# A transformer layer on eight cores: a mended opening, two more tiles transposed by TensorE, and scores written bank by bank

## The chip, the cores and the metric

The kernel runs on the 8 cores of one Trainium2 chip. Each core computes one sequence of the batch with the same program and its own activations; no core talks to another. The metric is device microseconds of the slowest core. "Core 2" below is the core that the profile page shows, the slowest of its execution.

## The reference

Each core holds x of 2048 rows (tokens) by 1024 columns. Layer norms have no scale or bias.

```python
xl = _layernorm(x)                       # eps 1e-5
kv = xl @ W.T;  K, V = kv[..., :d], kv[..., d:]
scores = jnp.einsum('bqd,bkd->bqk', xl, K) + mask      # causal
x = x + xl + jnp.einsum('bqk,bkd->bqd', jax.nn.softmax(scores, axis=-1), V)
xr = _layernorm(x).reshape(b, t, RAILS, RAIL_W)
y = jnp.einsum('btri,hrij->bthrj', xr, rail_maker)
z = jnp.einsum('bthrj,hrkj->bthrk', y, rail_up_proj)
x = x + jax.nn.gelu(z.reshape(b, t, -1), approximate=False) @ w_cproj.T
```

The last product has a contraction length of 16384 and is most of the work.

## The kernel before

Everything is placed and ordered by hand: SBUF is one arena, PSUM is one tensor `PS` of 8 banks of 512 float32 columns, every engine has one program (`tensor_program`, `vector_program`, `scalar_program`, `gpsimd_program`, `sync_program`), and semaphores are the only link between them. A name such as `v_lnTe` is a semaphore; its first letter is the engine that raises it (`p` TensorE, `v` VectorE, `a` ScalarE, `g` GpSimd, `d` a DMA). An engine never passes an instruction that waits. A "tile" is 128 of the 2048 rows; there are 16.

**Opening.** For each tile q: SyncE loads `x_t[:, q]`; VectorE takes the statistics (`v_norm1`); ScalarE makes the reciprocal deviation and the shift with small instructions and then writes the normed tile as bf16 (`xlroll`, four slots); the tile is transposed into `xl_fm`, tiles below `NP` by TensorE (`t_norm_transpose`, then VectorE's copy `v_norm_out`), the others by a DMA from SyncE's queue; and TensorE multiplies it with the value weights (`t_values`, 16 matmuls for each tile, two for each of the 8 chunks `c`). The weights `wv_bf` arrive in 8 DMAs from GpSimd's queue, and SyncE holds back the loads of tiles 3 to 6 until chunks 0, 2, 4 and 6 have landed. Results leave PSUM through `a_values_out` (ScalarE) and `v_values_out` (VectorE). `t_busy(n)` issues n matmuls of 128 columns whose results nobody reads.

**Keys.** `t_keys(th, j, bk)` makes 128 feature rows of the keys for one half `th` of the tokens: 16 matmuls into two banks, which ScalarE copies out (`a_keys_out`). Groups of the second half are spread between the first scores.

**Attention.** For q = 0..15, TensorE runs `t_scores(q)` (8 contraction chunks by up to four banks, from bank 0), then a key group while there is one, then `t_prob_values(q - 2)` in banks 4 and 5 or 6 and 7. VectorE adds the mask and takes the row maximum of q, ScalarE writes the exponentials (`a_exp_rows`), SyncE transposes them by DMA. `t_scores(q)` waits for the exponentials of q - 1, since both lie in the same banks.

**Second layer.** `t_rails` makes the hidden activations, ScalarE's Gelu writes them, and the last product is done as seven smaller products for each block (`t_p1` to `t_p7`, Strassen's scheme), 128 blocks in all, each product 4 matmuls into bank 0, 1, 2 or 3 and added by VectorE into `x_t` or `U` (`v_drain`). The last block has an order of its own; GpSimd adds `U` to `x_t`, and SyncE stores.

## Time and profile before

| | us |
|---|---|
| median of 3 runs | 1099.0 |
| lowest, highest | 1098.72, 1226.85 |
| the profiled execution | 1099.52 |
| its span on core 2, the slowest | 1097.8 |
| its spans on the 8 cores | 1093.2 to 1097.8 |
| TensorE busy on core 2 | 1078.9 (98% of the span) |

The span runs from the first to the last instruction of a core; some 1.7 us of the execution's own time lie outside it. A busy TensorE is not one at its peak: a matmul that runs at half the clock also counts as busy.

### The profile page before, as it was taken

To read this page: it belongs to the slowest core of one execution; us is meant where nothing else is said; L and a number is where in the kernel's file an instruction comes from. 1 tells how busy PE (TensorE), PEld (TensorE's weight loads), DVE (VectorE), ACT (ScalarE), POOL (GpSimd) and SP (SyncE) were. 2 spreads that over 40 slices of the span, in tenths; PEclk is the share of its full clock that TensorE was granted. 3 is DMA by queue.
4 is the path that set the end of the run, shared out by engine and by line. 5 is a ranking of instruction groups with operands and counts; after the bars stand their busy time and mean duration, and the time that the engine had idled before them with its cause. 6 is when DMAs were issued, how large, how long until landed. Compare 5 with 4: busy or idle time off the path is not lost.

```text
span 1097.8 us, 17671 instructions; the slowest of 8 cores (1093.2 to 1097.8 us)
## 1 busy us (share of the span) xinstructions
PE 1078.9 (98%) x5396; PEld 471.4 (43%) x5396; DVE 785.9 (72%) x1208; ACT 478.7 (44%) x620; POOL 438.9 (40%) x461
## 2 busy tenths in 40 slices
PE   7999999999999999999999999999999999999998
PEld 4434444444444444444444444444444444444443
DVE  3730255448887877888777878788878878887876
ACT  3723332226544444444444444444444444444442
POOL 3420011043644352616262625343443526161655
PEclk9999999999999999999999999999999999999999
DMA  9954024374540505040504042231405040505034
GB/s 191 248 79 78 13 42 73 62 114 85 87 70 8 78 1 77 1 78 1 78 1 78 12 66 29 50 44 34 68 11 77 2 78 1 77 1 78 1 125 183
DMA packets 68168, 67.99 MB, mean 62 GB/s; under 512 B 44144, under 2 KB 44144, under 8 KB 67824
## 3 DMA queue, kind: packets, MB, share of 16 engines
q0 software_dynamic: 21024, 39.86, 23.4%
q1 hardware_dynamic: 47056, 27.01, 9.9%
q8 instruction: 50, 0.82, 0.3%
q14 instruction: 38, 0.31, 0.1%
HBM read 88.08 MB, written 8.39 MB: 88 GB/s over the span
## 4 chain that ended last, share of the span: by engine, by line
PE 94%; DMA 2%; issue 1%; DVE 1%; ACT 1%; POOLq 0%; POOL 0%; SPq 0%; DVEq 0%; ACTq 0%
PE PS L555 71%; PE PS L495 5%; PE PS L480 5%; PE PS L523 5%; PE PS L464 4%; PE PS L547 4%; DMA x_t<-x 1%; DMA xl_fm<-xlroll 1%; DVE negmax L802 0%; PE PS L446 0%; DVE x_t L736 0%; ACT vt L908 0%; PE PS L510 0%; POOLq L947 0%; ACT xlroll L836 0%
## 5 line engine op out<-in xcount | busy, mean ns | idle before, releaser
L736 DVE TENSOR_TENSOR x_t<-PS,x_t 128x512 f32<-128x512 f32 x640 | 439.7, 688 | 162.4 <-PE PS L555 160.1
L943 ACT ACTIVATE h<-PS 128x2048 bf16<-128x2048 f32 x128 | 240.2, 1877 | 187.3 <-PE PS L547 187.3
L555 PE MATMUL PS<-T,h 128*128 128x512 bf16 x1024 | 263.5, 380 | 0.0
L312 POOL TENSOR_TENSOR T<-wlo 128x512 bf16<-128x512 bf16 x64 | 72.4, 1158 | 293.0 <-DVE S L774 284.7
L312 POOL TENSOR_TENSOR T<-whi,T 128x512 bf16<-128x512 bf16 x120 | 139.0, 1189 | 54.8 <-DVE S L774 52.6
L904 ACT COPY x_t<-PS 128x512 f32<-128x512 f32 x128 | 74.6, 583 | 188.5 <-PE PS L555 188.5
L555 PEld LDWEIGHTS PS<-T,h 128*128 128x128 bf16 x1024 | 95.1, 98 | 120.2 <-issue 14.0
L555 PE MATMUL PS<-whi,S 128*128 128x512 bf16 x512 | 131.3, 379 | 1.3 <-DVE x_t L736 1.0
L555 PE MATMUL PS<-whi,h 128*128 128x512 bf16 x512 | 132.1, 380 | 0.2 <-ACT PS L900 0.2
L555 PE MATMUL PS<-T,S 128*128 128x512 bf16 x512 | 131.4, 379 | 0.1
L555 PE MATMUL PS<-wlo,h 128*128 128x512 bf16 x512 | 131.4, 379 | 0.0
L555 PE MATMUL PS<-wlo,S 128*128 128x512 bf16 x512 | 131.4, 379 | 0.0
L900 ACT COPY PS<-x_t 128x512 f32<-128x512 f32 x128 | 75.7, 591 | 79.9 <-DVE x_t L736 79.9
L736 DVE TENSOR_TENSOR U<-PS,U 128x512 f32<-128x512 f32 x120 | 81.7, 681 | 0.6 <-PE PS L555 0.6
L312 POOL TENSOR_TENSOR wlo<-whi,wlo 128x512 bf16<-128x512 bf16 x64 | 78.4, 1255 | 4.7 <-DMA whi<-wcT 2.2
L555 PEld LDWEIGHTS PS<-whi,S 128*128 128x128 bf16 x512 | 48.4, 97 | 65.5 <-issue 13.4
L555 PEld LDWEIGHTS PS<-T,S 128*128 128x128 bf16 x512 | 49.9, 98 | 61.2 <-issue 1.7
L555 PEld LDWEIGHTS PS<-wlo,h 128*128 128x128 bf16 x512 | 50.1, 98 | 60.4
L555 PEld LDWEIGHTS PS<-wlo,S 128*128 128x128 bf16 x512 | 50.0, 98 | 60.4 <-issue 0.2
L295 POOL TENSOR_SCALAR xlroll<-x_t,rstd,nmr 128x1024 bf16<-128x1024 f32 x15 | 18.7, 1251 | 134.1 <-ACT nmr L935 134.1
L555 PEld LDWEIGHTS PS<-whi,h 128*128 128x128 bf16 x512 | 45.0, 98 | 60.1 <-issue 14.3
L464 PE MATMUL PS<-wv_bf,xl_fm 128*128 128x512 bf16 x256 | 60.5, 393 | 6.2 <-DVE xl_fm L789 3.7
(83 smaller groups left out, 945.6 us busy)
## 6 DMA issues: line engine op xcount, KB each, us to landing
wlo<-wcT POOLq DMA_DIRECT2D x64, 256.0 KB, 7.3
...
```

The source lines that it names most:

```text
L295: e.tensor_scalar(out=xl2(q), in0=x_t[:, q, :], scalar1=rstd[:, q:q + 1], scalar2=nmr[:, q:q + 1], op0=ALU.mult, op1=ALU.add).then_inc(g_x ...
L312: i = e.tensor_tensor(out=out[:, z, :], in0=a[:, z, :], in1=b[:, z, :], op=ALU.subtract)
L464: i = e.matmul(PS[:, po + eh * 512: po + eh * 512 + 512], xl_fm[:, c, qt * 128:(qt + 1) * 128], wv_bf[:, c, eh * 512:(eh + 1) * 512], star ...
L480: i = e.matmul(bank(bk + kbb), wk_bf[:, c, j * 128:(j + 1) * 128], xl_fm[:, c, t0:t0 + 512], start=(c == 0), stop=(c == NCH - 1))
L495: i = e.matmul(PS[:, kb * 512: kb * 512 + wdt], xl_fm[:, c, q * 128:(q + 1) * 128], kf[:, c, kb * 512: kb * 512 + wdt], start=(c == 0), st ...
L523: i = e.matmul(bank(4 + 2 * (q % 2) + eh), PT_of(q)[:, kt, :], vt[:, kt, eh * 512:(eh + 1) * 512], start=(kt == 0), stop=(kt == q))
L547: i = e.matmul(bank(bk + zi).rearrange("p (s t) -> p s t", s=2), railw[r0:r0 + 32, cc, hh, :], rows[r0:r0 + 32], start=True, stop=True)
L555: i = e.matmul(bank(bk), A[:, z, j * 128:(j + 1) * 128], B[:, z, :], start=(first and z == 0), stop=(z == 3), skip_group_check=True)
L736: e.tensor_tensor(out=acc, in0=bank(bk), in1=acc, op=ALU.add).then_inc(v_cpe, 1)
L900: e.copy(out=bank(3), in_=x_t[:, pi % 8, 0:512]).then_inc(a_pre, 1)
L904: e.copy(out=x_t[:, pi % 8, 0:512], in_=bank(3)).then_inc(a_out, 1)
L943: e.activation(out=h[Bk % 2][:, R % 2, :, :, :].rearrange("p z s t -> p z (s t)"), in_=bank(bk, 4).rearrange("p (z k) -> p z k", k=512), f ...
```

## The change

Seven edits, all in the order of work and in the places of PSUM; every result is computed as before.

1. GpSimd issues its small memsets and iotas ahead of the first two weight loads, SyncE no longer holds back tile 3, and the opening of TensorE and VectorE is written in another order, with 20 fillers more ahead of tile 2.
2. `NP` goes from 10 to 12: tiles 10 and 11 are transposed by TensorE, tiles 12 to 15 by DMA.
3. ScalarE takes the small norm instructions of tiles 10 to 15 two tiles at a time.
4. Key groups of the second half alternate between banks 4, 5 and 2, 3 (`keys_at`), and the last group is split over q = 6 and q = 7.
5. From q = 8 on, scores go bank by bank; q = 8 and 10 lie in banks 1 to 3 (`scores_at`), and some banks are written before the wait for the exponentials of q - 1.
6. VectorE adds the attention result of tile 15 before its first drain of a product, and ScalarE's `a_first_half(e, 1)` goes behind a Gelu.
7. Two products of the very last block, their drains and the last store are cut into halves of 256 columns.

```diff
-    NP = 10
+    NP = 12
+    def keys_at(j):
+        return 4 if j in (0, 2) else 2
+    def scores_at(q):
+        return 1 if q in (8, 10) else 0
...
         for q in range(NT):
-            if 3 <= q <= 6:
+            if 4 <= q <= 6:
                 e.wait_ge(d_wv[2 * (q - 3)], 16)
...
     def gpsimd_program(e):
-        for c in range(2):
-            e.dma_start(out=wv_bf[:, c, :], in_=wvT_h[c * 128:(c + 1) * 128, :]).then_inc(d_wv[c], 16)
...
-        for c in range(2, NCH):
+        for c in range(NCH):
             e.dma_start(out=wv_bf[:, c, :], in_=wvT_h[c * 128:(c + 1) * 128, :]).then_inc(d_wv[c], 16)
...
-        t_busy(e, 20)
+        t_busy(e, 24)
         t_norm_transpose(e, 1, 1)
         t_values(e, 0, 0, 1)
         t_values(e, 1, 0, 1)
+        t_busy(e, 20)
+        t_norm_transpose(e, 2, 0)
         t_values(e, 0, 1, 2)
         t_values(e, 1, 1, 2)
...
+        t_values(e, 0, 6, 8)
+        t_values(e, 1, 6, 8)
+        t_values(e, 2, 6, 7)
+        t_values(e, 3, 6, 7)
         e.wait_ge(a_ve, 1)
         t_norm_transpose(e, 4, 2)
+        t_values(e, 2, 7, 8)
         t_values(e, 3, 7, 8)
...
-            if q < NCH - 1:
-                e.wait_ge(a_ke, NCH + q + 1 if q else NCH)
-                t_keys(e, 1, q + 1, 2)
+            if q < 6:
+                e.wait_ge(a_ke, NCH + q if q < 3 else NCH + q + 1)
+                t_keys(e, 1, q + 1, keys_at(q + 1))
+            if q == 6:
+                e.wait_ge(a_ke, 2 * NCH - 1)
+                t_keys(e, 1, 7, 2, 0, 1)
+            if q == 7:
+                t_keys(e, 1, 7, 2, 1, 2)
...
     def t_scores(e, q):
...
+            if q == NCH:
+                e.wait_ge(a_ke, 2 * NCH + 1)
+                ahead, behind = (1, 2), (0,)
+            elif q in (9, 11):
+                e.wait_ge(a_exp, q - 1)
+                ahead, behind = (0,), (1, 2)
+            elif q == 10:
+                e.wait_ge(a_exp, q - 1)
+                ahead, behind = (2,), (0, 1)
+            elif q == 12:
+                e.wait_ge(a_exp, q - 1)
+                ahead, behind = (3,), (0, 1, 2)
+            else:
+                ahead, behind = (), (0, 1, 2, 3)
+            for kb in ahead:
+                for c in range(NCH):
+                    t_score(e, q, c, kb)
             e.wait_ge(a_exp, q)
+            for kb in behind:
+                for c in range(NCH):
+                    i = t_score(e, q, c, kb)
...
         v_norm_out(e, 0, 0)
+        v_norm_out(e, 1, 1)
         v_norm1(e, 2)
-        v_norm_out(e, 1, 1)
+        v_norm1(e, 3)
         v_norm_out(e, 2, 0)
...
         v_norm1(e, 12)
+        v_norm1(e, 13)
+        v_norm_out(e, 9, 1)
         v_values_out(e, 7)
-        v_norm_out(e, 9, 1)
...
-                v_drain(e, pi, 1, 0, x_t[:, tt, 0:512])
                 if pi == 0:
                     v_attend(e, NT - 1)
+                v_drain(e, pi, 1, 0, x_t[:, tt, 0:512])
...
+        for q in range(10, NT, 2):
+            a_norm1(e, q, q + 2)
+            a_norm1_out(e, q)
+            a_norm1_out(e, q + 1)
...
+            if q < 6:
+                a_keys_out(e, 1, q + 1, keys_at(q + 1))
+            if 6 <= q < 8:
+                a_last_keys_out(e, q - 6)
...
+                a_gelu_out(e, 3, 4)
                 a_first_half(e, 1)
-                a_gelu_out(e, 3, 4)
```

TensorE at the start, from the transposes of tile 1 to those of tile 3. `eye` alone is a filler, `eye,xlroll` a transpose of a tile, `wv_bf,xl_fm` a matmul of the values; what stands in brackets is waited for. Before:

```order
L446 MATMUL PS<-eye,xlroll 128x128 x7
L464 MATMUL PS<-wv_bf,xl_fm 128x512 [waits v_lnTe,d_wv0]
L464 MATMUL PS<-wv_bf,xl_fm 128x512
L464 MATMUL PS<-wv_bf,xl_fm 128x512 [waits v_lnTe]
L464 MATMUL PS<-wv_bf,xl_fm 128x512
L464 MATMUL PS<-wv_bf,xl_fm 128x512 [waits d_wv1]
L464 MATMUL PS<-wv_bf,xl_fm 128x512 x3
L446 MATMUL PS<-eye,xlroll 128x128 [waits a_xl,v_lnTe]
```

Now:

```order
L460 MATMUL PS<-eye,xlroll 128x128 x7
L478 MATMUL PS<-wv_bf,xl_fm 128x512 [waits v_lnTe,d_wv0]
L478 MATMUL PS<-wv_bf,xl_fm 128x512
L478 MATMUL PS<-wv_bf,xl_fm 128x512 [waits v_lnTe]
L478 MATMUL PS<-wv_bf,xl_fm 128x512
L488 MATMUL PS<-eye 128x128 x20
L460 MATMUL PS<-eye,xlroll 128x128 [waits a_xl,v_lnTe]
L460 MATMUL PS<-eye,xlroll 128x128 x7
L478 MATMUL PS<-wv_bf,xl_fm 128x512 [waits d_wv1]
L478 MATMUL PS<-wv_bf,xl_fm 128x512 x3
```

The second weight chunk moved behind the transposes of tile 2, and fillers stand in its place.

VectorE ahead of tile 9's values (`COPY xl_fm` is the copy of a transposed tile, `CAST vt` that of a tile of values, `BN_STATS` and `BN_AGGR` the statistics). Before:

```order
L795 CAST vt<-PS 128x1024 [waits p_vmm]
L789 COPY xl_fm<-PS 128x8x128 [waits p_lnT]
L781 BN_STATS bnst<-x_t 128x6 [waits d_x13]
L782 BN_STATS bnst<-x_t 128x6
L784 BN_AGGR mv<-bnst 128x2 [waits v_bn]
L795 CAST vt<-PS 128x1024 [waits p_vmm]
```

Now:

```order
L850 BN_STATS bnst<-x_t 128x6
L852 BN_AGGR mv<-bnst 128x2 [waits v_bn]
L857 COPY xl_fm<-PS 128x8x128 [waits p_lnT]
L863 CAST vt<-PS 128x1024 [waits p_vmm]
L849 BN_STATS bnst<-x_t 128x6 [waits d_x14]
```

The copy of tile 9 stood ahead of the statistics of tile 13 and now stands behind them.

TensorE at q = 7 and 8 of the attention (`wk_bf` a key matmul, `kf,xl_fm` a score, `vt,PT` a product with the values), now:

```order
L535 MATMUL PS<-kf,xl_fm 128x512 [waits a_exp]
L535 MATMUL PS<-kf,xl_fm 128x512 x15
L494 MATMUL PS<-xl_fm,wk_bf 128x512 x8
L561 MATMUL PS<-vt,PT_lob 128x512 [waits v_x2,d_pt1]
L561 MATMUL PS<-vt,PT_lob 128x512 x11
L535 MATMUL PS<-kf,xl_fm 128x512 [waits a_ke]
L535 MATMUL PS<-kf,xl_fm 128x512 x7
L535 MATMUL PS<-kf,xl_fm 128x128 x8
L535 MATMUL PS<-kf,xl_fm 128x512 [waits a_exp]
L535 MATMUL PS<-kf,xl_fm 128x512 x7
```

Before, the scores of q = 7 were followed by the 12 matmuls of `PT_lob` alone, and all 24 scores of q = 8 stood behind one wait for `a_exp`, 512 and 128 columns by turns.

## Rows read from the trace of the kernel before

**Rows 1.** The page: span, busy time by engine, and one costly group.

```profile
span 1097.8 us, 17671 instructions; the slowest of 8 cores (1093.2 to 1097.8 us)
...
PE 1078.9 (98%) x5396; PEld 471.4 (43%) x5396; DVE 785.9 (72%) x1208; ACT 478.7 (44%) x620; POOL 438.9 (40%) x461
...
L904 ACT COPY x_t<-PS 128x512 f32<-128x512 f32 x128 | 74.6, 583 | 188.5 <-PE PS L555 188.5
```

**Rows 2.** Waits of TensorE on core 2: us in total, times, longest.

```profile
PE PS L464 <- DVE xl_fm L789: 3.7, 2, 3.1
PE PS L464 <- DMA xl_fm<-xlroll: 2.4, 1, 2.4
...
PE PS L495 <- ACT P_lo L924: 0.7, 1, 0.7
PE PS L495 <- ACT P_hi L924: 0.6, 2, 0.4
...
PE PS L480 <- ACT kf L912: 0.4, 1, 0.4
```

**Rows 3.** Timeline of TensorE on core 2, opening: start, length, instruction, idle before.

```profile
16.26 2.72 PE L464 MATMUL PS<-wv_bf,xl_fm 128*128 128x512 bf16 x6 [3.11 <-DVE xl_fm L789]
...
33.90 1.89 PE L464 MATMUL PS<-wv_bf,xl_fm 128*128 128x512 bf16 x8 [0.62 <-DVE xl_fm L789]
...
51.22 0.61 PE L446 MATMUL PS<-eye,xlroll 128*128 128x128 bf16 x8
51.67 5.34 PE L464 MATMUL PS<-wv_bf,xl_fm 128*128 128x512 bf16 x24
59.40 22.57 PE L464 MATMUL PS<-wv_bf,xl_fm 128*128 128x512 bf16 x96 [2.39 <-DMA xl_fm<-xlroll]
81.80 17.43 PE L480 MATMUL PS<-xl_fm,wk_bf 128*128 128x512 bf16 x80
```

**Rows 4.** Stretches of core 2: busy by engine, then granted clock, DMA share, GB/s.

```profile
16.00:20.00 4.00, 3.74 (x16) 1.89 (x17) 0.26 (x2) 1.85 (x5) 1.19 (x1) 0.57 1.04 182
...
60.00:64.00 4.00, 4.00 (x12) 1.47 (x11) 0.00 (x0) 3.35 (x8) 1.69 (x3) 0.57 1.24 181
```

**Rows 5.** Timeline of VectorE on core 2: statistics of tiles 2 and 3.

```profile
13.94 0.69 DVE L781 BATCH_NORM_STATS2 bnst<-x_t 128x6 f32<-128x512 f32 x1 [2.47 <-DMA x_t<-x]
...
20.47 0.69 DVE L781 BATCH_NORM_STATS2 bnst<-x_t 128x6 f32<-128x512 f32 x1
```

**Rows 6.** Load of tile 3 (asked for at 10.0 us): time from issue to landing.

```profile
DMA to landing us min/median/max: 9.7/9.7/9.7
```

**Rows 7.** The same of tiles 12 and 13, asked for at 30.6 and 31.1 us.

```profile
DMA to landing us min/median/max: 17.1/18.3/19.5
```

**Rows 8.** Timeline of ScalarE on core 2: norms of tiles 10 and 11, exponentials of q = 7.

```profile
50.65 1.24 ACT L836 ACTIVATE xlroll<-x_t,nmr,rstd 128x1024 bf16<-128x1024 f32 x1
...
163.55 1.11 ACT L924 ACTIVATE P_lo<-PS,negmax 128x1024 bf16<-128x1024 f32 x1 [5.46 <-DVE negmax L802]
```

**Rows 9.** Timeline of TensorE on core 0: first key matmuls.

```profile
78.21 4.48 PE L480 MATMUL PS<-xl_fm,wk_bf 128*128 128x512 bf16 x20
```

**Rows 10.** Spans of the cores with their clock.

```profile
core 0: 1095.8 us, clock 0.999
```

**Rows 11.** Timeline of TensorE on core 2, from the scores of q = 7 to those of 8.

```profile
161.56 2.75 PE L523 MATMUL PS<-vt,PT_lob 128*128 128x512 bf16 x12
165.01 4.06 PE L495 MATMUL PS<-kf,xl_fm 128*128 128x512 bf16 x24 [0.70 <-ACT P_lo L924]
```

**Rows 12.** Timeline of VectorE on core 2, start of the second layer and last drain.

```profile
261.30 0.68 DVE L736 TENSOR_TENSOR x_t<-PS,x_t 128x512 f32<-128x512 f32 x1
...
262.15 1.28 DVE L811 SCALAR_TENSOR_TENSOR x_t<-PS,rl,x_t 128x1024 f32<-128x1024 f32 x1
...
1093.84 0.69 DVE L736 TENSOR_TENSOR x_t<-PS,x_t 128x512 f32<-128x512 f32 x1 [0.30 <-POOL x_t L287]
```

**Rows 13.** Chain that ended last: start, us, what, near the end of the span.

```profile
1078.15 10.52 PE PS L555 x48
```

More of the change, by code:

```diff
@@ L474, in t_busy, with t_keys @@
             e.matmul(PS[:, 7 * 512:7 * 512 + 128], eye[:], eye[:], start=True, stop=True)
-    def t_keys(e, th, j, bk):
+    def t_keys(e, th, j, bk, b0=0, b1=2):
         for c in range(NCH):
-            for kbb in range(2):
+            for kbb in range(b0, b1):
                 t0 = th * 1024 + kbb * 512
@@ L621, in t_p4 @@
         u, pi = Bk // 4, 2 * Bk + j
-        e.wait_ge(v_cpe, 6 * pi + (4 if pi == 8 * NU - 1 else 3))
+        e.wait_ge(v_cpe, 6 * pi + 3)
         if j == 0:
@@ L628, in t_p4, with t_p7_halves, t_p4_halves, t_half_product @@
         t_product(e, 2, A22(Bk % 2), T4[u % 2], j, False)
+    def t_p7_halves(e, Bk, j):
+        u, pi = Bk // 4, 2 * Bk + j
+        e.wait_ge(v_cpe, 6 * pi)
+        t_half_product(e, 2, S3[Bk % 2], T3(u % 2), j, 0, True)
+        t_half_product(e, 4, S3[Bk % 2], T3(u % 2), j, 256, True)
+    def t_p4_halves(e, Bk, j):
+        u, pi = Bk // 4, 2 * Bk + j
+        e.wait_ge(v_cpe, 6 * pi + 4)
+        t_half_product(e, 2, A22(Bk % 2), T4[u % 2], j, 0, False)
+        e.wait_ge(v_cpe, 6 * pi + 5)
+        t_half_product(e, 4, A22(Bk % 2), T4[u % 2], j, 256, False)
+    def t_half_product(e, bk, A, B, j, c0, first):
+        for z in range(4):
+            i = e.matmul(bank(bk)[:, 0:256], A[:, z, j * 128:(j + 1) * 128], B[:, z, c0:c0 + 256],
+                         start=(first and z == 0), stop=(z == 3), skip_group_check=True)
+        i.then_inc(p_cpz, 1)
     def vector_program(e):
@@ L657, in vector_program @@
         v_norm1(e, 12)
+        v_norm1(e, 13)
+        v_norm_out(e, 9, 1)
         v_values_out(e, 7)
-        v_norm_out(e, 9, 1)
-        for q in range(8, NT):
-            if q < 11:
-                v_norm1(e, q + 5)
+        v_norm1(e, 14)
+        v_norm_out(e, 10, 0)
+        v_values_out(e, 8)
+        v_norm1(e, 15)
+        v_norm_out(e, 11, 1)
+        for q in range(9, NT):
             v_values_out(e, q)
@@ L728, in vector_program, with v_drain_half @@
         e.wait_ge(g_fin, 22)
-        v_drain(e, pi, 6, 1, x_t[:, 7, 512:1024])
+        v_drain(e, pi, 7, 1, x_t[:, 7, 512:1024])
         e.wait_ge(g_fin, 23)
-        v_drain(e, pi, 7, 2, x_t[:, 15, 0:512])
+        v_drain_half(e, pi, 8, 2, x_t[:, 15, 0:256])
+        v_drain_half(e, pi, 9, 4, x_t[:, 15, 256:512])
+    def v_drain_half(e, pi, n, bk, acc):
+        e.wait_ge(p_cpz, 7 * pi + n)
+        e.tensor_tensor(out=acc, in0=bank(bk)[:, 0:256], in1=acc, op=ALU.add).then_inc(v_cpe, 1)
     def v_drain(e, pi, n, bk, acc):
@@ L902, in a_first_half_out @@
     def a_first_half_out(e, pi):
-        e.wait_ge(p_cpz, 7 * pi + (5 if pi == 8 * NU - 1 else 6))
+        e.wait_ge(p_cpz, 7 * pi + 6)
         e.copy(out=x_t[:, pi % 8, 0:512], in_=bank(3)).then_inc(a_out, 1)
@@ L912, in a_keys_out, with a_last_keys_out @@
         e.copy(out=kf[:, j, th * 1024:(th + 1) * 1024], in_=bank(bk, 2)).then_inc(a_ke, 1)
+    def a_last_keys_out(e, half):
+        e.wait_ge(p_kmm, 2 * NCH + half)
+        e.copy(out=kf[:, 7, 1024 + half * 512:1536 + half * 512], in_=bank(2 + half)).then_inc(a_ke, 1)
     def a_rail_weights_out(e, cc):
```

132 lines of the change are left out of this document (67 added, 65 removed).

## The prediction, made before the changed kernel was run

> **What bounds the kernel now.** I read the page first, then TensorE's waits, then its timeline where it waits, then what those waits hang on. TensorE is busy for 98% of the span [rows 1], and of the 1.9% left only pieces of a few us each can be moved. TensorE waits in two places that the change touches: in the opening (3.7 us for VectorE's copies of transposed tiles, 2.4 us for a tile that a DMA transposes) and between the keys and the scores of q = 8 to 10 (0.4 + 0.7 + 0.6 us) [rows 2]. No edit removes a matmul of the result. So the most that the change can give is some 10 us of 1099, and a gain of 2% (22 us) has no source. A difference of 2% is about what a measurement of this kernel can tell from no change, so "within 2%" is nearly certain; the question is where inside it.
>
> All sums are for the profiled execution, 1099.52 us with a span of 1097.8 on core 2; the median of the runs shown is 1099.0, so I take 0.5 off at the end.
>
> **Prices from rows.** A matmul of 512 columns at full clock takes (17.43 - 0.17) / 80 = 0.216 us from start to start [rows 3], and a tile's values (16 of them) 3.45 us. The eight transposes of a tile take 51.67 - 51.22 = 0.45 us. A wait costs TensorE its idle time and 0.17 us more, because the next matmul starts only after the last has left the array: 161.56 + 12 x 0.216 = 164.15, and the scores of q = 8 start at 165.01, 0.86 later, of which 0.70 are called idle [rows 11]. After a wait the clock may fall to its lower level (1.2 GHz): the stretches from 16 and from 60 us, each begun by one, have a mean granted clock of 0.57 [rows 4], and a length at half clock costs half of itself, 1.7 us for 3.4.
>
> **Edits 2 and 3, tiles 10 and 11 by TensorE.** Before, tile 9's values end at 51.67 + 24 x 0.216 = 56.85, and tile 10's start at 59.40 [rows 3]: 2.55 us, and then half clock until about 63.9, another 1.7. ScalarE had finished tile 10 at 50.65 + 1.24 = 51.89 [rows 8], so the time went into the DMA. TensorE could have had it 5 us sooner. The price is 2 x 0.45 = 0.9 us of TensorE and two copies on VectorE that hide behind a whole tile of values each. Tile 12 is now the first that a DMA transposes. TensorE needs it two tiles later, at about 64, while ScalarE writes it near 56; before, from the end of tile 10 on ScalarE to TensorE's start passed 7.5 us. That leaves half a us, and less traffic is under way by then. I count no wait.
>
> **Edit 1, the opening.** Two limits end it, and the later counts.
> *(a) Continuous work.* Tile 2's statistics start at 13.94, when it lands [rows 5]; 1.6 us of statistics, some 1.1 of small ScalarE instructions and 1.24 for the tile make 17.9. (TensorE's 3.11 us of idle ahead of 16.26 were for tile 1's copy, which stood behind these statistics [rows 3]; this copy now comes first and that wait is gone.) From 17.9 TensorE has 60 matmuls and the transposes of tiles 2, 3 and 4, 12.9 + 1.35, so tile 4's values can start at 32.3; I take 32.5, against 33.90 before. From there 12 tiles and 7 transposes take 41.4 + 3.15 = 44.6: keys at 77.1. This needs tile 3 in SBUF by about 17.4. It was asked for at 10.0 and took 9.7 [rows 6], landing at 19.7; now it is asked for right behind tile 2, which lands at 13.9. At the 182 GB/s of that stretch [rows 4] its 512 KB take 2.9 us alone and 4.3 with one chunk of weights (256 KB) beside it. I take 18.2, which puts (a) 0.8 later, keys at 77.9; the bounds are 16.8 and the old 19.7, where (a) is 2.3 later.
> *(b) Tile 13's landing.* Tile 9's copy now stands behind the statistics of tile 13, which lands at 31.1 + 19.5 = 50.6 [rows 7]. Statistics (1.6) and copy (0.7) make 52.9, and 7 tiles with 2 transposes take 25.05: keys at 78.0. This is a new wait on VectorE; behind it stand the copy and the casts of tiles 7 and 8. Before, tile 9's values started at 51.67 + 1.73 = 53.4, so it bites only a TensorE that is early.
> On core 2 that is 78.0 against 81.80, **-3.8**. The ends are 77.1 and, with tile 3 late and one clock fall (2.3 + 1.7), 81; I take 78, to which both limits come. The opening's waits differ from core to core: keys start at 78.21 on core 0 [rows 9].
>
> **Edit 4 and 5, keys and scores.** The key wait (0.37 + 0.17) goes: a group now waits for the group before the last. At q = 8, TensorE gets 8 key matmuls (1.73) ahead of the 12 of q = 5, so the scores of q = 8 are reached 1.73 + 2.59 = 4.3 after those of q = 7 end, where it waited 3.45. What they wait for is now ScalarE's copy of the last key half, behind the exponentials of q = 7: these end at 163.55 + 1.11 = 164.7 [rows 8], and 512 columns copy in 0.58 (line L904) [rows 1], so 165.3, or 3.8 after the end of the scores. Covered by 0.5. At q = 9 to 11, 8 matmuls (1.73, 1.28, 1.73) go ahead of a wait of at most 0.57. All four waits go: 0.54 + 0.87 + 0.57 + 0.37, and 0.17 at q = 11, **-2.5**. Bank order costs nothing by the nearest rows: the four matmuls of a product of the second layer all go into one bank, and 48 of them take (10.52 - 0.17) / 48 = 0.216 each [rows 13]. If the cover failed at q = 8 alone, 0.9 would stay.
>
> The row on 8 narrow transposes gives 56 ns each, with a weight load for each. The Trainium skill's page "TensorE: Matmul & The Clock Gate", section "Back-to-back issue gap", has about 81 ns for a stream of load and matmul of 128 columns. By that, the 16 new transposes and the 16 narrow scores now grouped at q = 8 and 12 would cost 32 x 25 ns = 0.8 us more, and the sum would end 0.8 higher; it is an estimate from that page, and the row speaks against it.
>
> **Edit 6.** VectorE's first drain stood at 261.30, then the attention result (262.15, 1.28) [rows 12]. Turned round, the drain ends some 1.5 later, and TensorE's fourth product waits for it; TensorE then stands for about a us. But the rails behind it, which waited for the attention result, run without a wait: +0.4 net by my count. Gelu ahead of ScalarE's copy lets the table load and Gelu behind them start up to 1 us earlier. The wait of TensorE there is among its small ones, under 0.6 [rows 2]. I take 0, bounds -0.6 and +0.8.
>
> **Edit 7.** The last drain waits for GpSimd until 1093.84 [rows 12]. Two halves cost between one whole drain (0.69) and two (1.38), and the last store carries half. 0, bounds -0.3 and +0.5.
>
> **Sum.** Core 2: -3.8 - 2.5 = -6.3, a span of 1091.5. Core 0 has 1095.8 [rows 10] with its keys at 78.21 [rows 9], so 1017.6 behind them against 1016.0 on core 2; with keys at 77.5 and 2.5 less it ends at 1092.6. The slowest core is then at about 1092.3, the execution at 1094.0, the median at **1093.5**.
>
> **Rivals.**
> *Only the scores give.* The opening is set by what DMAs bring, and total bytes are the same: tile 3 comes no earlier, since the weights share the engines, and tile 13 comes later as the key weights are asked for sooner. For: every wait of the opening ends on a landing or one step behind. Against: 4.2 us on core 2 hang on a DMA transpose that is gone. Opening 0 to -1.5: 1095 to 1096.5, and 1097.3 with edit 6 at its bound.
> *The change doesn't do what it says at q = 8.* The wait moves from the exponentials to the key copy behind them. For: both stand on ScalarE in that order. Against: the 0.5 us of cover. 1094.4.
> *All of it, and more.* Tile 3 lands at 16.8, limit (b) is loose on each core and the second layer gains its 0.6: keys at 77, and behind them core 2's 1016.0 on the slowest too: 77 + 1016.0 - 2.5 - 0.6 + 1.7 - 0.5 = 1091.
> *Slower than before.* The clock. TensorE waits anew between the fillers (done by 15) and tile 2 (17.9), again for tile 3, again for tile 9; each can put it on 1.2 GHz at 1.7 a time [rows 4]. It decides once the keys start after 81.8 + 2.5 = 84.3 on some core, which needs a late tile 3 and three such falls or more: with four, 77.1 + 2.3 + 6.8 = 86.2, giving 1101. For: 3.1 us of idle were followed by 0.57 [rows 2, 4]. Against: these idle stretches are shorter than that one, and fillers stand between them. The same page of the Trainium skill, section "Why this matters for your kernels", says that idle gaps between bursts of matmuls bring the clock down; the two rows at 0.57 agree.
>
> **How the numbers follow.** Forecast (1092 to 1095) 0.60; only the scores 0.19; q = 8 0.08; more 0.08; slower than before 0.04; 0.01 for anything else. The range reaches down to the rival with more and up through "only the scores": 1091 to 1097.3. Faster by over 2% needs 1077: 0.01. Slower by over 2% needs 1121: 0.01. Within 2%: 0.98.
>
> **What would show it.** In the profile after: TensorE's waits without a row for a DMA-transposed `xl_fm`, for `kf`, and for the exponentials; keys starting at 77 to 79 on all cores, 81.8 nowhere; the scores of q = 8 right behind the product ahead of them; the fourth product of the second layer 1 us later against its predecessor, the rails right behind; clock 1.00 from 34 us on. I would be wrong if tile 3 lands as late as before, if a row of VectorE's copies waits for tile 13 well beyond 51, or if the clock shows two low stretches in the opening.

## The result and the profile after

| | before | after |
|---|---|---|
| median of 13 runs each, us | 1099.26 | 1095.74 |
| lowest | 1097.2 | 1093.69 |
| ratio of the runs, 95% interval | | 0.9969 [0.9959, 0.9979] |
| profiled execution | 1099.52 | 1095.29 |
| its span on core 2, the slowest of both | 1097.8 | 1093.8 |

The changed kernel is 3.4 us faster by the ratio, with certainty, and far within 2%. The prediction had 1093.5 (5.5 faster) with a range of 1091.0 to 1097.3: right in sign, class and range, but its likeliest case ended at 1095 and the time lies above it. The interval is 0.2% wide, so a measurement of this kernel tells far less than the 2% that the prediction names. (Executions in which one die ran at a lower clock are left out of all ratios and means.)

The page of the kernel after. TensorE is busy for the same 98% as in [rows 1].

```profile
span 1093.8 us, 17652 instructions; the slowest of 8 cores (1088.3 to 1093.8 us)
...
PE 1071.1 (98%) x5337; PEld 475.0 (43%) x5444; DVE 786.3 (72%) x1212; ACT 476.2 (44%) x609; POOL 437.5 (40%) x461
```

TensorE's waits on core 2 after (us in total, times, longest), against [rows 2]:

```profile
PE PS L460 <- ACT xlroll L970: 4.4, 3, 2.3
PE PS L593 <- DVE x_t L804: 3.1, 3, 2.3
...
PE PS L561 <- DMA PT_last<-P_hi: 0.6, 1, 0.6
PE PS L548 <- DMA abB<-abp: 0.4, 1, 0.4
```

The waits for exponentials, for `kf` and for a DMA-transposed tile are gone, as forecast. In their place stand one of 2.3 us in the opening, one of 2.3 us at a product of the second layer (L593), and two for DMAs (the transposed probabilities of tile 15, the rail tables) that core 2 did not have.

**Opening.** TensorE's timeline on core 2, against [rows 3]:

```profile
13.93 0.59 PE L478 MATMUL PS<-wv_bf,xl_fm 128*128 128x512 bf16 x2 [0.51 <-DVE xl_fm L857]
14.36 1.28 PE L488 MATMUL PS<-eye 128*128 128x128 bf16 x20
17.95 1.01 PE L460 MATMUL PS<-eye,xlroll 128*128 128x128 bf16 x8 [2.31 <-ACT xlroll L970]
18.75 4.35 PE L478 MATMUL PS<-wv_bf,xl_fm 128*128 128x512 bf16 x14
...
34.27 1.89 PE L478 MATMUL PS<-wv_bf,xl_fm 128*128 128x512 bf16 x8 [0.34 <-DVE xl_fm L857]
...
59.40 0.61 PE L460 MATMUL PS<-eye,xlroll 128*128 128x128 bf16 x8
59.84 19.16 PE L478 MATMUL PS<-wv_bf,xl_fm 128*128 128x512 bf16 x86
78.84 1.46 PE L494 MATMUL PS<-xl_fm,wk_bf 128*128 128x512 bf16 x6
```

Stretches of the same core, against [rows 4]: length, busy (instructions) of PE, PEld, DVE, ACT, POOL, then granted clock, DMA share, GB/s.

```profile
16.00:20.00 4.00, 2.05 (x11) 1.28 (x12) 1.37 (x3) 3.64 (x9) 1.20 (x1) 0.71 1.07 163
20.00:24.00 4.00, 3.95 (x22) 1.97 (x22) 0.34 (x1) 0.00 (x0) 1.20 (x1) 0.86 1.05 203
...
60.00:64.00 4.00, 4.00 (x21) 1.82 (x19) 2.95 (x3) 3.06 (x7) 1.74 (x2) 1.00 0.77 152
```

Tile 2's transposes start at 17.95 (forecast 17.9), after 2.31 us of idle; behind it the clock is at its lower level (1.2 GHz) for 3.4 us. The same idle stands on all eight cores, the low stretch on five (cores 1, 2, 3, 4 and 7). Core 1 has a second one, from 10.0 to 13.4 us, and the latest keys: two low stretches in the opening are a sign that the prediction named for being wrong. From tile 4 on TensorE never stops: 34.27 + 44.57 = 78.84, where 44.6 was forecast. The stretch from 60 us is at full clock, and the keys start at 78.84 instead of 81.80. On the eight cores they start at 77.5 to 79.9, mean 78.4 (forecast 77 to 79); before, 77.6 to 81.8, mean 79.1. The gain at the keys is thus 3.0 us on core 2 and 0.7 in the mean of the cores.

VectorE shows where the 2.31 come from; the last row is that of SyncE's loads of tiles 1 and 2, of which tile 2 is the 9.6, asked for at 1.98:

```profile
13.09 0.69 DVE L857 COPY xl_fm<-PS 128x1024 bf16<-128x1024 bf16 x1 [1.79 <-PE PS L460]
13.70 0.68 DVE L849 BATCH_NORM_STATS2 bnst<-x_t 128x6 f32<-128x512 f32 x1
...
15.21 0.67 DVE L849 BATCH_NORM_STATS2 bnst<-x_t 128x6 f32<-128x512 f32 x1
...
46.63 0.67 DVE L849 BATCH_NORM_STATS2 bnst<-x_t 128x6 f32<-128x512 f32 x1
...
DMA to landing us min/median/max: 6.6/8.1/9.6
```

The second row is tile 2: it had landed at 11.6, but its statistics stand behind tile 1's copy, for which VectorE sat idle for 1.79 us. It is so on all eight cores: tile 2 lands at 10.3 to 12.4, and its statistics start at 12.6 to 14.7 without a wait of their own. Tile 3's (15.21) follow without a wait, so tile 3 had landed by 15.2; 18.2 was forecast. Tile 13's (46.63) wait for nothing either: limit (b) of the prediction was loose.

**Keys and scores.** TensorE on core 2, q = 7 and 8, against [rows 11], and ScalarE there:

```profile
153.34 3.62 PE L535 MATMUL PS<-kf,xl_fm 128*128 128x512 bf16 x15
156.80 1.89 PE L494 MATMUL PS<-xl_fm,wk_bf 128*128 128x512 bf16 x8
158.52 2.75 PE L561 MATMUL PS<-vt,PT_lob 128*128 128x512 bf16 x12
161.11 4.06 PE L535 MATMUL PS<-kf,xl_fm 128*128 128x512 bf16 x23
165.01 1.24 PE L561 MATMUL PS<-vt,PT_loa 128*128 128x512 bf16 x5
```

```profile
158.79 1.11 ACT L1011 ACTIVATE P_lo<-PS,negmax 128x1024 bf16<-128x1024 f32 x1 [5.02 <-DVE negmax L872]
...
159.90 0.58 ACT L998 CAST kf<-PS 128x512 bf16<-128x512 f32 x1
```

The copy of the last key half ends at 160.48 and the scores begin at 161.11 without idle: a cover of 0.6, forecast 0.5. The scores of q = 8 are 16 matmuls of 512 columns and 8 of 128: 165.01 - 161.11 - 16 x 0.216 = 0.44, or 55 ns for each narrow one with its own weights. The Trainium skill's page "TensorE: Matmul & The Clock Gate", section "Back-to-back issue gap", gives about 81 ns for such a stream; the trace does not agree here, and no part of the shortfall is of this kind.

**Start of the second layer.** TensorE on core 2, then VectorE, against [rows 12]; then the chain of work that ended last (start, us, what).

```profile
248.56 7.07 PE L561 MATMUL PS<-vt,PT_last 128*128 128x512 bf16 x32 [0.56 <-DMA PT_last<-P_hi]
255.46 1.03 PE L593 MATMUL PS<-wlo,h 128*128 128x512 bf16 x4
...
260.48 1.02 PE L593 MATMUL PS<-T,S 128*128 128x512 bf16 x4 [2.26 <-DVE x_t L804]
261.43 0.39 PE L585 MATMUL PS<-xl_fm,abA 32*128 32x512 bf16 x4
```

```profile
246.87 1.23 DVE L809 TENSOR_TENSOR T<-whi,T 128x2048 bf16<-128x2048 bf16 x1 [2.87 <-DMA whi<-wcT]
...
257.37 0.69 DVE L842 TENSOR_TENSOR S<-h,S 128x1024 bf16<-128x1024 bf16 x1 [0.17 <-DVE S L833]
...
258.23 1.28 DVE L881 SCALAR_TENSOR_TENSOR x_t<-PS,rl,x_t 128x1024 f32<-128x1024 f32 x1
259.44 1.28 DVE L804 TENSOR_TENSOR x_t<-PS,x_t 128x512 f32<-128x512 f32 x2
```

```profile
236.89 9.89 DMA whi<-wcT
```

The last of four loads of `whi` (half of the first projection weights) takes 9.9 us. VectorE waits 2.9 us for it and then works without a break to 257.98; only then come the attention result of tile 15 and, behind it since edit 6, the first drain. TensorE reaches its fourth product at 258.05 and waits for that drain until 260.48. The rails behind it no longer wait. Two things thus meet: a load that takes longer, and edit 6. TensorE's being early is not one of them, since the load is asked for behind its scores of q = 15 and so moves with it: before, on core 2, the last of these loads was asked for at 241.87 and took 8.2 us, and VectorE waited for 1.2.

### The profile page after: what moved, and what is told of

The parts are those of the page before. It is cut to its first block, busy times and chain, and to the rows that moved or that the text cites. A ratio compares the mean times of both kernels' runs of the same rounds, so it can differ in the third digit from the quotient of the medians.

```text
span 1093.8 us, 17652 instructions; the slowest of 8 cores (1088.3 to 1093.8 us)
## 1 busy us (share of the span) xinstructions
PE 1071.1 (98%) x5337; PEld 475.0 (43%) x5444; DVE 786.3 (72%) x1212; ACT 476.2 (44%) x609; POOL 437.5 (40%) x461
## 4 chain that ended last, share of the span: by engine, by line
PE 91%; DMA 3%; issue 2%; DVE 2%; ACT 0%; POOL 0%; POOLq 0%; DVEq 0%; SPq 0%; ACTq 0%
PE PS L593 70%; PE PS L535 5%; PE PS L478 5%; PE PS L585 4%; PE PS L561 4%; PE PS L494 3%; DMA abB<-abp 2%; DMA whi<-wcT 1%; DMA x_t<-x 1%; PE PS L460 1%; DVE x_t L804 0%; DVE U L804 0%; ACT xlroll L970 0%; DVE bnst L849 0%; PE PS L548 0%
## 5 line engine op out<-in xcount | busy, mean ns | idle before, releaser
L593 PE MATMUL PS<-T,h 128*128 128x512 bf16 x1012 | 260.6, 380 | 1.1 <-issue 1.0
L593 PEld LDWEIGHTS PS<-T,h 128*128 128x128 bf16 x1020 | 94.7, 98 | 119.8 <-issue 14.0
L593 PE MATMUL PS<-T,S 128*128 128x512 bf16 x500 | 129.8, 379 | 3.1 <-DVE x_t L804 2.3
L593 PE MATMUL PS<-whi,h 128*128 128x512 bf16 x495 | 130.3, 380 | 1.4 <-DVE U L804 0.6
L593 PE MATMUL PS<-whi,S 128*128 128x512 bf16 x501 | 129.8, 379 | 1.7 <-DVE x_t L804 0.9
L593 PE MATMUL PS<-wlo,h 128*128 128x512 bf16 x491 | 128.7, 379 | 1.1
L593 PE MATMUL PS<-wlo,S 128*128 128x512 bf16 x495 | 128.7, 379 | 0.7
L320 POOL TENSOR_TENSOR wlo<-whi,wlo 128x512 bf16<-128x512 bf16 x64 | 77.8, 1244 | 7.5 <-DMA whi<-wcT 5.2
L593 PEld LDWEIGHTS PS<-T,S 128*128 128x128 bf16 x512 | 49.8, 98 | 63.8 <-issue 4.3
L593 PEld LDWEIGHTS PS<-whi,S 128*128 128x128 bf16 x512 | 48.5, 97 | 64.8 <-issue 12.6
L593 PEld LDWEIGHTS PS<-wlo,h 128*128 128x128 bf16 x512 | 50.1, 98 | 60.4
L593 PEld LDWEIGHTS PS<-wlo,S 128*128 128x128 bf16 x508 | 49.6, 98 | 59.9 <-issue 0.2
L593 PEld LDWEIGHTS PS<-whi,h 128*128 128x128 bf16 x512 | 45.0, 98 | 59.7 <-issue 14.3
L309 POOL DMA_DIRECT2D wlo<-wcT x64 | 34.8, 556 | 66.8 <-PE PS L593 64.4
## 6 DMA issues: line engine op xcount, KB each, us to landing
wv_bf<-wvT POOLq DMA_DIRECT2D x8, 256.0 KB, 16.1
```

What stands on the lines that cost most here:

```text
L309: e.dma_start(out=wlo[u % 2][:, i, :], in_=wc_h[zc * 128:(zc + 1) * 128, :]).then_inc(d_wlo[u % 2], 16)
L320: i = e.tensor_tensor(out=out[:, z, :], in0=a[:, z, :], in1=b[:, z, :], op=ALU.subtract)
L593: i = e.matmul(bank(bk), A[:, z, j * 128:(j + 1) * 128], B[:, z, :], start=(first and z == 0), stop=(z == 3), skip_group_check=True)
```

## The experiments

GpSimd, VectorE and the DMAs differ from core to core, and the metric takes the worst of eight. So each row has, beside the median and its ratio, the mean over the runs of two numbers: the mean of the eight cores' spans, and the slowest core's span. The kernel before ran beside them on the same chip.

| kernel | median | ratio, 95% interval | mean of cores | slowest core | before on that chip |
|---|---|---|---|---|---|
| e1, edits 1, 2, 3 alone | 1100.1 | 1.0013 [0.9996, 1.0029] | 1093.7 | 1098.9 | 1094.1, 1097.3 |
| e2, edits 4, 5 alone | 1095.2 | 0.9965 [0.9952, 0.9977] | 1091.4 | 1093.6 | same |
| e3, changed, without 6 | 1094.1 | 0.9955 [0.9938, 0.9973] | 1090.7 | 1092.5 | same |
| e4, changed, 60 fillers | 1092.9 | 0.9947 [0.9930, 0.9964] | 1089.5 | 1091.6 | same |
| e5, changed, without 1 | 1095.2 | 0.9946 [0.9934, 0.9959] | 1090.8 | 1093.5 | 1095.8, 1099.1 |
| e6, changed, without 2 | 1098.0 | 0.9971 [0.9960, 0.9982] | 1092.4 | 1096.0 | same |
| e7, changed, `whi` early | 1096.8 | 0.9960 [0.9945, 0.9975] | 1091.7 | 1095.2 | same |
| e8, changed, tables early | 1096.4 | 0.9955 [0.9942, 0.9968] | 1091.0 | 1094.5 | same |
| e9, changed, again | 1095.6 | 0.9969 [0.9957, 0.9981] | 1090.8 | 1094.1 | 1094.2, 1097.3 |
| e10, changed, without 7 | 1095.2 | 0.9966 [0.9953, 0.9979] | 1090.4 | 1093.5 | same |
| e11, 60 fillers, without 6 | 1092.4 (of 3 runs) | 0.9943 [0.9924, 0.9962] | 1089.4 | 1090.9 | same |
| e12, e11 and tables early | 1092.0 | 0.9944 [0.9931, 0.9958] | 1089.5 | 1091.1 | same |

The chips of e1 to e4 and of e9 to e12 give the kernel before the same numbers, so these rows compare directly; on the chip of e5 to e8 it is 1.6 slower, and those rows are compared among themselves.

The same from the traces, one execution each, mean over eight cores: when the keys start, from there to the end of the last product with the values, and from there to the end; then TensorE's idle in front of three places.

| | keys | to last value product | rest | tables | `PT_last` | `x_t` at the first products |
|---|---|---|---|---|---|---|
| before | 79.1 | 178.3 | 837.6 | 0.20 | 0.03 | 0.29 |
| changed | 78.4 | 176.1 | 836.2 | 0.19 | 0.38 | 0.87 |
| changed, again (e9) | 78.0 | 176.3 | 836.5 | 0.24 | 0.43 | 1.18 |
| e1 | 78.4 | 178.9 | 836.4 | 0.28 | 0.42 | 0.55 |
| e2 | 79.2 | 175.6 | 837.3 | 0.14 | 0.00 | 0.15 |
| e3 | 77.8 | 176.3 | 836.3 | 0.30 | 0.48 | 0.35 |
| e4 | 77.5 | 175.7 | 836.2 | 0.14 | 0.00 | 0.80 |
| e5 | 79.2 | 175.9 | 836.0 | 0.24 | 0.11 | 0.82 |
| e11 | 77.3 | 175.7 | 836.2 | 0.12 | 0.00 | 0.38 |

### e1: the opening alone

The kernel before with `NP = 12`, SyncE's hold from tile 4 on, the new opening of GpSimd, TensorE and VectorE, and norms in pairs.

```diff
-    NP = 10
+    NP = 12
-            if 3 <= q <= 6:
+            if 4 <= q <= 6:
```

> The kernel before with edits 1, 2 and 3 alone (opening, tiles 10 and 11 by TensorE, norms in pairs). Theory A: the opening has its own price and the rest has its own. Keys start at 77.5 to 80 us as in the changed kernel (before: 77.6 to 81.8), a new wait of 2.3 us for tile 2's transposes on every core and one low stretch of the clock on about half of them; the four waits between keys and scores stay; the mean of the cores' spans 0.5 to 1 us under before, the slowest core 1 to 2 under. Rival B: what is gained in the opening is lost at the start of the second layer, where the second half of the first projection weights lands when DMA allows; then keys start early all the same, but the fourth product waits over 1 us more and the spans are those of before within 0.5 us.

Measured: no gain of the median (ratio 1.0013, with 1 inside its interval), mean of cores 0.5 lower, slowest core 1.6 higher. Keys start at 77.6 to 79.1 on all cores, so the opening does what it should. From there to the last value product the cores need 0.6 more than before. TensorE's waits on core 5, the slowest of the profiled execution:

```profile
PE PS L554 <- DVE x_t L739: 1.4, 2, 0.9
PE PS L546 <- DMA xl_fm<-xl: 0.8, 1, 0.8
PE PS L522 <- DMA PT_last<-P_hi: 0.8, 1, 0.8
...
PE PS L546 <- DVE x_t L814: 0.7, 1, 0.7
...
PE PS L509 <- DMA abB<-abp: 0.5, 1, 0.5
```

This core waits for rail tables (`abB`), probabilities, normed rows and, through VectorE, weights, four things that come by DMA; four of eight cores wait for the first and five for the second. They are not the cores that are ahead: the five have their keys at 78.3 to 79.1, the other three at 77.6 to 78.3. The loss is of Rival B's kind, but being ahead is not its reason. Theory A failed on the slowest core, which it had faster. The twelve executions run from 1097.1 to 1104.7, five of them over 1101, and the profiled one (1097.5) is among the fastest; what made the slow ones is not seen.

### e2: keys and scores alone

```diff
-                t_keys(e, 1, q + 1, 2)
+                t_keys(e, 1, q + 1, keys_at(q + 1))
...
+            for kb in ahead:
+                for c in range(NCH):
+                    t_score(e, q, c, kb)
             e.wait_ge(a_exp, q)
```

> The kernel before with edits 4 and 5 alone (key groups in two bank pairs, scores bank by bank). Theory A: the four waits go (on core 2: 0.54 + 0.87 + 0.57 + 0.37 + 0.17) and nothing comes back before the second layer: from the first key matmul to the last product with the values 175.3 us instead of 177.8, mean span 2 to 2.5 us under before. Rival B: the TensorE that is earlier stands at the last tile's transposed probabilities and at the fourth product, for the weights asked for late: up to 1.5 us of the 2.5 come back there, mean span 1 to 1.5 under before.

Measured: mean of cores 2.8 lower, median 3.6 lower: as much as the whole change. From the keys to the last value product six of the eight cores need 175.44 us; before, five needed 178.04. That is 2.60 (forecast 2.5), with no new idle at `PT_last`. Theory A holds. Why the median of the slowest core gains 1 us more than the mean is not settled by this run.

### e3: without edit 6

```diff
-                if pi == 0:
-                    v_attend(e, NT - 1)
                 v_drain(e, pi, 1, 0, x_t[:, tt, 0:512])
+                if pi == 0:
+                    v_attend(e, NT - 1)
...
-                a_gelu_out(e, 3, 4)
                 a_first_half(e, 1)
+                a_gelu_out(e, 3, 4)
```

> The changed kernel without edit 6 (VectorE's first drain ahead of the attention result of tile 15, ScalarE's first half ahead of the Gelu, as before). Theory A: the order of VectorE is half of the new wait at the fourth product. That wait (2.26 us on core 2, 0.2 to 2.15 on the others) shrinks by 1.3 where it is over 1.3, and goes elsewhere; the rails behind wait again some 0.5, and the two small stalls near 275 us come back (0.5). Net on cores with the large wait -0.5 to -0.8, on the others +0.3 to +0.5: mean span within 0.4 of the changed kernel. Rival B: the wait is the late weights alone; then the fourth product waits as long as in the changed kernel and the run is 0.5 to 1 us slower.

Measured: slowest core 1092.5 against 1094.1 for the changed kernel (e9), mean the same (1090.7 against 1090.8). TensorE on core 5, whose probabilities were as late as core 2's above:

```profile
248.36 7.07 PE L561 MATMUL PS<-vt,PT_last 128*128 128x512 bf16 x32 [0.75 <-DMA PT_last<-P_hi]
...
258.74 1.02 PE L593 MATMUL PS<-T,S 128*128 128x512 bf16 x4 [0.72 <-DVE x_t L804]
260.41 0.40 PE L585 MATMUL PS<-xl_fm,abA 32*128 32x512 bf16 x4 [0.65 <-DVE x_t L881]
```

0.72 + 0.65 in place of 2.26. Theory A holds in kind: edit 6 costs a core with late weights, gives a little to the others, and the slowest core is one with late weights. Its net of 0.5 to 0.8 on such cores was too small beside the 1.6 of the slowest core.

### e4: fillers over the new wait

```diff
-        t_busy(e, 20)
+        t_busy(e, 60)
         t_norm_transpose(e, 2, 0)
```

> The changed kernel with 60 fillers instead of 20 ahead of tile 2's transposes (their results are read by nobody). Theory A: the 2.31 us of idle there are what lets the clock fall behind tile 2 on five of eight cores, at 1.7 us each. The idle goes under 0.3 us, no core has a stretch at the lower clock between 17 and 22 us, keys start at 77.2 to 78 on all cores; mean span 1 us under the changed kernel, the slowest core 1 to 2 under. Rival B: the clock falls whatever TensorE did in the 2 us before (it has the long idle start behind it), so the low stretches stay on as many cores and the time is that of the changed kernel within 0.3.

Measured: mean of cores 1.3 under the changed kernel (e9), slowest core 2.5 under, median 2.7 under on a chip with the same before. TensorE on core 1, and its stretches:

```profile
13.72 3.51 PE L488 MATMUL PS<-eye 128*128 128x128 bf16 x60
17.31 0.61 PE L460 MATMUL PS<-eye,xlroll 128*128 128x128 bf16 x8
```

```profile
16.00:20.00 4.00, 3.85 (x41) 2.41 (x38) 0.83 (x2) 3.07 (x7) 1.71 (x2) 1.00 1.07 161
```

The idle is gone, and from 16 us to the last matmul no core has a low stretch of the clock, here and in e11 and e12: 24 cores without one, against 5 of 8 with one near 18 to 20 us in the changed kernel and 3 of 8 in e9. Theory A holds for the clock. It does not account for all of the time: against e9 the keys are 0.5 earlier, and another 0.6 is gained between the keys and the last value product, where no core waits for `PT_last` any more. What this second part goes with is told in the next section, under the sum. The Trainium skill's page "TensorE: Matmul & The Clock Gate", section "Why this matters for your kernels", says that idle gaps between bursts of matmuls bring the clock down; the traces agree in kind, with 2.31 us of idle and half of the cores.

### e5 and e6: without edit 1, without edit 2

```diff
-        t_busy(e, 24)
+        t_busy(e, 20)
         t_norm_transpose(e, 1, 1)
...
         v_norm_out(e, 0, 0)
-        v_norm_out(e, 1, 1)
         v_norm1(e, 2)
+        v_norm_out(e, 1, 1)
```

> The changed kernel without edit 1: GpSimd, SyncE, TensorE and VectorE open in the order of before; tiles 10 and 11 stay with TensorE. The changed kernel has a mean of the cores' spans of 1090.8 us and a slowest core at 1093.9 (means over its runs). Theory A: the new opening order is worth little, because its wait for tile 2 and the low stretch behind it give back what it gained; the mean span is 0 to 1 us over that of the changed kernel, and keys start at 77.5 to 80. Rival B: edit 1 is where the opening's gain lies, as predicted; then keys start 2 to 4 us later on the cores where tile 2's copy comes late, and mean and slowest rise by 2 us or more.

```diff
-    NP = 12
+    NP = 10
```

> The changed kernel without edit 2: tiles 10 and 11 are transposed by DMA again, with VectorE's two copies left out. Theory A: a TensorE that comes earlier to tile 10 waits for its DMA on most cores, 2.4 us and a low stretch of the clock behind it on some; keys start 2 to 4 us later there, mean span 1 to 2.5 us over the changed kernel. Rival B: the DMA is late on a few cores only, as in the kernel before (keys at 81 on two of eight); then mean span is 0 to 0.5 over, 16 transposes cost the 0.9 us that they save, and only the slowest core rises.

No run of the changed kernel stands on this chip; e8 (below) is nearest to it. Without edit 1 the mean is 0.3 and the slowest core 1.0 *under* e8: its keys are 0.8 later (79.2 against 78.4), but it waits 0.11 for `PT_last` where e8 waits 0.60. Edit 1 does bring the keys forward, and as written it is worth nothing at the end of the span here. Without edit 2 the mean is 1.3 and the slowest core 1.5 over e8. Core 0 of that execution shows why:

```profile
61.60 4.43 PE L478 MATMUL PS<-wv_bf,xl_fm 128*128 128x512 bf16 x10 [5.24 <-DMA xl_fm<-xlroll]
```

5.24 us for one transposed tile, a low stretch behind it, keys at 85.15. On three other cores the wait is 0.5 to 0.95, on four there is none. Edit 2 takes away a tail: few cores are hit, as Rival B had it, and the mean is in Theory A's range.

### e7 and e8: loads asked for earlier

For e7, the scores of q = 15 go chunk by chunk and raise `p_kf2` behind chunk 1; for e8, `abA` is asked for when tile 15 has read the first four chunks of the value weights.

```diff
-                e.wait_ge(p_smm, NT)
+                e.wait_ge(p_kf2, 1)
                 g_load_whi(e, 0)
+                e.wait_ge(p_smm, NT)
                 g_T1(e, 0)
```

> The changed kernel with the second half of the first projection weights asked for some 6 us earlier: the scores of q = 15 run chunk by chunk and raise a semaphore after chunk 1, when the SBUF under those weights is free. Theory A: the wait for the last transposed probabilities (0.56 us on core 2, behind these weights in the DMA engines) goes, the weights land before VectorE wants them, and of the 2.26 us at the fourth product the 1.3 for the attention result remain at most 1.0: mean span 0.8 us under the changed kernel, slowest core 1.5 to 2.5 under. Rival B: VectorE's own work sets the fourth product, or the early loads delay the tile of probabilities or the normed rows that are asked for at the same time: within 0.3 of the changed kernel.

```diff
-        e.wait_ge(p_vmm, NT)
+        e.wait_ge(p_wv4, 1)
         e.dma_start(out=abA[:].rearrange("p c h k -> p (c h k)"), in_=abp_h[0:128, :]).then_inc(d_ab, 16)
+        e.wait_ge(p_vmm, NT)
```

> The changed kernel with the first of the two 1 MB loads of rail tables asked for 1.7 us earlier, when the value weights under it have been read by tile 15. Theory A: the wait of TensorE for them between keys and scores (0.4 to 0.6 us on three of eight cores, over 1 us in some runs) shrinks or goes, mean span 0.2 to 0.4 under the changed kernel, slowest core 0.5 to 1 under. Rival B: the loads end when the DMA engines have moved all that is queued, whatever the order: no change in the mean within 0.2.

e7: the idle at `PT_last` and at the fourth product is gone on all eight cores (at most 0.3 left): with the weights landed early `PT_last` takes 6.0 us (mean of the cores) and VectorE waits for no weights, so late weights were behind both. But the time is not better than e8's: mean and slowest core are 0.7 over it, which so few executions hardly resolve, and in the traces it needs 2.1 us more to the last value product (178.2 against 176.1) and 1.1 less behind it (835.1 against 836.2). TensorE on core 5, its stretches, and the DMA that it waits for (time from issue to landing):

```profile
243.71 0.44 PE L594 MATMUL PS<-xl_fm,abA 32*128 32x512 bf16 x4 [3.15 <-DMA xl_fm<-xlroll]
244.09 8.24 PE L570 MATMUL PS<-vt,PT_hia 128*128 128x512 bf16 x30
```

```profile
240.00:244.00 4.00, 0.85 (x7) 0.20 (x5) 2.98 (x5) 1.78 (x3) 1.74 (x2) 0.99 1.26 179
244.00:248.00 4.00, 4.00 (x15) 1.45 (x12) 3.75 (x3) 3.62 (x5) 4.00 (x3) 0.58 1.23 117
```

```profile
DMA to landing us min/median/max: 13.9/13.9/13.9
```

The early weights (1 MB) go between a tile of normed rows and its transposing DMA, which now takes 13.9 us (10.4 to 13.9 on the eight cores, against 3.1 to 3.7 in the changed kernel); the first rails wait for it, and on three cores the clock falls behind it. Half of Theory A held and its sum failed: Rival B.

e8: the idle for the tables is gone on all cores (0.00 against 0.19 and 0.24), but whether the time follows cannot be said without a run of the changed kernel on that chip. e12 against e11 says no.

### e9 to e12: the kernel again, without edit 7, and the best of it

> The changed kernel itself, unchanged, on the chip of the three that follow. Measured before against the kernel before: ratio 0.9969. If the ratio is one of the kernels and not of the chip, it is 0.996 to 0.998 here; if chips differ in it (the kernel before had a mean span of 1094.1 us on one chip and 1095.8 on another), it may be 0.995.

> The changed kernel without edit 7 (the last block's two products, their drains and the last store whole, as before). Theory A, from the traces: from the start of the last product to the end of the span 5.6 us as before instead of 5.1, with nothing else moved: mean span 0.5 us over the changed kernel. Rival B, the prediction's value: 0 (within 0.3), since GpSimd's add sets when the last drain may start.

```diff
-                    t_p7_halves(e, Bk, j)
+                    t_p7(e, Bk, j)
...
-                    t_p4_halves(e, Bk, j)
+                    t_p4(e, Bk, j)
```

e9 gives 0.9969 again. e10 is not slower than e9: mean 0.4 lower, slowest 0.6 lower, about as much as five runs each can resolve. From the start of the last product to the end of the span it takes 5.1 us (mean of eight cores) and e9 5.0. My theory, read off before and after (5.6 and 5.0), was wrong: e1, which has no halves, has 4.9 too. So edit 7 brings nothing, as predicted; what goes with the 0.6 between before and the changed kernel is told in the last section.

> The changed kernel with 60 fillers ahead of tile 2's transposes and without edit 6. Theory A: the two gains lie at different waits and add up: slowest core 3 us under the changed kernel (2.3 from the fillers, 1.4 from VectorE's order), mean span 1.3 to 1.6 under. Rival B: a TensorE that is 1 to 2 us earlier at the second layer waits for weights and transposes there; then no more than the better of the two, mean span 1.2 under.

> The kernel of the run before this one (60 fillers, without edit 6), and the first load of the rail tables asked for 1.7 us earlier. Theory A: the wait of TensorE for these tables (0.4 to 1.1 us on a third of the cores) is gone on nearly all cores, mean span another 0.2 to 0.3 us lower, slowest core 0.5 lower. Rival B: no change in the mean within 0.2, the time lost again at the transposed probabilities of q = 15.

Both edits are those of e3 and e4; e12 adds that of e8. e11: slowest core 3.2 under e9, mean 1.4 under. The two gains add up, as Theory A had it. e12 is within 0.2 of it: the tables' idle is 0.00, and on one core normed rows come 2.7 us late instead. The mean is as Rival B had it; `PT_last`, its place for the loss, has no wait. From the waits of e12 on its slowest core, 4:

```profile
PE PS L589 <- DMA xl_fm<-xl: 2.7, 1, 2.7
```

These two are the fastest kernels of the study: 1092.4 and 1092.0, against 1095.6 for e9 and 1099.2 for before in the runs beside them, and their intervals lie below e9's point.

## Why the prediction was right or wrong

**What held.** Waits that vanish (scores, keys, DMA-transposed tile 10); 2.5 us for edits 4 and 5 (2.60); the cover at q = 8 (0.5, measured 0.6); 44.6 us from tile 4 to the keys (44.57); no cost for bank order or narrow scores; edit 7 at 0; no clock fall from tile 4 to the keys.

**Edit 1, (a).** Tile 2 was forecast at 17.9 and came at 17.95, but by luck. The forecast let its statistics start when it lands, at 13.94; it landed at 11.6, and what held them until 13.70 was the new order of VectorE, with tile 1's copy ahead. That this copy now comes first was counted as a wait gone; it moved the wait to tile 2. The sum had 32.5 + 0.8 for tile 4's values; they start at 34.27. Tile 3 was early, so the 0.8 should have gone; in its place came one clock fall (1.7) and the 0.34 of idle for tile 4's copy. The fall was priced rightly and put into the bounds, and into the rival that ends slower, instead of the sum, though the text named this very wait (fillers done by 15, tile 2 at 17.9). It should have stood in the sum for half of the cores. Keys on core 2: 78.84 against 78.0, 0.8 of the shortfall.

**Edit 1, (b).** Tile 13 did not bind: its statistics start at 46.63, while the copy of tile 9 was forecast to wait for a landing at 50.6.

**The sum.** "With keys at 77.5 and 2.5 less it ends at 1092.6" for core 0, and 1016.0 less 2.5 behind the keys on core 2: this step failed. It let every gain at the keys reach the end, and no sentence of the prediction argued that. (It then took 1092.3 for the slowest core, below its own 1092.6.) Measured on core 2, the stretch from the keys to the last value product is 1.08 us longer than forecast: idle 0.40 for the tables, 0.56 for `PT_last`, and 0.17 more for each, less 0.2 that the scores gave beyond the 2.5 or that stays unassigned.

TensorE did not come early to these DMAs. In all kernels but e7 it is ready for `PT_last` 8.1 to 8.2 us after SyncE asked for it, on core 2 before and after alike; the DMA took 7.25 before and 8.62 after. The tables took 15.6 and 16.4 with TensorE ready after some 16.1. What grew is the time of the DMA, and for `PT_last` the traces show what goes with it. DMA traffic of core 2 after in 40 slices of 0.25 us, from the moment `PT_last` is asked for (239.8), and one of its queues there; then the 40 slices of before, from 244.8:

```profile
GB/s 164 156 147 156 90 49 90 131 189 205 156 172 221 156 213 197 205 225 194 260 229 165 28 9 8 9 39 281 292 286 291 295 271 263 225 188 165 205 216 206
...
q8 instruction: 1, 0.02, 0.5%
```

```profile
GB/s 123 172 189 197 205 172 213 197 180 197 172 172 180 172 188 221 207 217 176 237 282 289 291 291 290 287 277 261 237 198 164 172 226 200 212 175 151 228 207 274
```

After, one packet of 16 KB, a fetch of program instructions, runs from 244.70 to 245.58, and the traffic nearly stops from 245.3 to 246.5. Before, there is no such packet and no hole. In the changed kernel, e1, e3, e8, e9 and e10 the packet lies inside this DMA on all 48 cores, with a stretch of 1.0 to 2.1 us in which the core's traffic stays under 60 GB/s, and the DMA takes 8.2 to 8.5 us (mean of the cores). In before, e2, e4, e5, e6, e11 and e12 it lies outside on all 56, such a stretch is 0.9 us at most but for one core (1.4), and the DMA takes 6.5 to 7.3. In the changed kernel the fetch starts 3.0 to 5.4 us behind the request; with the 40 fillers more of e4 the nearest one starts nearly 7 us ahead of it. No run moved the fetch alone, so that it is the cause is not shown; but it fits each of the thirteen kernels, and TensorE being early fits none of them.

**Edit 6.** Taken as 0, bounds -0.6 and +0.8. The wait at the fourth product was forecast at about 1 us and is 0.2 to 2.3, and 2.26 on core 2, because VectorE's chain before it starts when `whi` lands. By e3 edit 6 costs the slowest core 1.6, and e11 against e4 has 0.7; the bound was too low for a core whose weights are late. From the last value product to the end core 2 needed 0.3 more than before, where the same was forecast. That is too kind to the start of the second layer: the very end is 0.6 shorter on core 2, which was not forecast (last section), so that some 0.9 was lost in between. 0.84 + 1.08 + 0.32 are, up to rounding, the 2.3 us between 1091.5 and 1093.8.

**The rivals.** The time falls into "only the scores give" (1095 to 1096.5), and e2 confirms it: edits 4 and 5 alone give 1095.2. Its reason was half right. Waits for DMAs take part of the gain, yet not those of the opening, where tile 3 (landed at 14.8 on core 2) and tile 13 (46.3) came early; they take it at the end of the attention.

**Open.** Whether the instruction fetch causes the longer DMA or only goes with it: a run that moves it by a few fillers and nothing else would tell. Why the last load of `whi` takes 9.8 us or more on some cores, 15 of the 48 with the fetch inside and none of the 56 without. And the statistics of tile 2 ahead of tile 1's copy in the new opening, which would start them at 11.6 instead of 13.7 on core 2, was not tried.
